# Weighted one-hot flags by scalar_tensor_tensor instead of tensor_scalar on VectorE

**Trace summary.** How to read it: one execution, slowest core, us unless ns; L and a number is a source line. 1 busy time by engine, 2 the same in 40 slices (tenths; PEclk the granted TensorE clock), 3 DMA queues, 4 the chain that set the end, 5 groups by cost and what they waited for, 6 DMA issues and landing times. The chain is left out here.

```text
span 4114.9 us, 115055 instructions
## 1 busy us (share of the span) xinstructions
PE 3386.4 (82%) x24310; PEld 3078.9 (75%) x24311; DVE 3344.9 (81%) x11630; ACT 2818.9 (69%) x5830; POOL 3050.5 (74%) x3131
## 2 busy tenths in 40 slices
PE   6877777777777777778773999999999999999983
PEld 5766666666666666666663998998899899898882
DVE  5888877887787787878878888888888888888887
ACT  4655555555555555555554998999899899888872
POOL 6777777777777777777764777777777777777775
PEclk8999999999999999999995999999999999999995
DMA  7322222222222222222221222222222222222222
GB/s 159 67 60 60 60 60 60 60 59 59 59 60 60 60 59 60 59 60 59 60 62 47 61 59 57 59 59 60 59 59 60 57 60 60 59 60 59 59 55 56
DMA packets 224590, 253.42 MB, mean 62 GB/s; under 512 B 100945, under 2 KB 173650, under 8 KB 224258
## 3 DMA queue, kind: packets, MB, share of 16 engines
q0 software_dynamic: 99264, 211.16, 21.4%
q1 hardware_dynamic: 124994, 39.31, 4.1%
HBM read 238.61 MB, written 14.02 MB: 61 GB/s over the span
## 5 line engine op out<-in xcount | busy, mean ns | idle before, releaser
L539 POOL DMA_INDIRECT rows<-hi_rows,idx_g x1664 | 1585.2, 953 | 507.2 <-issue 490.8
L539 POOL DMA_INDIRECT rows<-x_rows,idx_g x1412 | 1381.5, 978 | 444.3 <-issue 414.5
L803 PE MATMUL psU<-x_parts,picks 128*128 128x256 f32 x9800 | 1257.0, 283 | 73.3 <-DVE picks L1442 58.6
L803 PEld LDWEIGHTS psU<-x_parts,picks 128*128 128x128 f32 x9800 | 1182.2, 189 | 77.9 <-issue 58.8
L951 ACT ACTIVATE picks<-picks,one_col 128x512 fp32r<-128x512 f32 x1200 | 773.8, 708 | 0.0
L657 PE MATMUL psU<-rows,ident 128*128 128x272 f32 x1664 | 493.7, 420 | 307.3 <-DMA rows<-hi_rows,idx_g 261.6
L1448 DVE TENSOR_SCALAR S<-psC,neg_local_g,weight_g 128x128 f32<-128x128 f32 x1680 | 677.0, 404 | 1.4 <-PE psP L784 0.9
L1469 DVE TENSOR_TENSOR hj<-hj,psP 128x129 f32 x1664 | 472.3, 284 | 247.7 <-PE psP L784 213.0
L784 PE MATMUL psP<-rows,S 128*128 x3328 | 567.9, 306 | 116.7 <-SPq L448 60.2
L710 PE MATMUL psP<-rows,S 128*128 128x136 f32 x3328 | 531.0, 297 | 136.6 <-DVE acc L1225 120.2
L784 PEld LDWEIGHTS psP<-rows,S 128*128 128x128 f32 x3328 | 471.2, 195 | 192.7 <-issue 164.2
(11 more groups left out here) (175 smaller groups left out, 3332.9 us busy)
## 6 DMA issues: line engine op xcount, KB each, us to landing
rows<-hi_rows,idx_g POOLq DMA_INDIRECT x1664
rows<-x_rows,idx_g POOLq DMA_INDIRECT x1412
starts<-starts_flat SPq DMA_DIRECT2D x832, 8.0 KB
starts<-starts_flat SPq DMA_DIRECT2D x832, 0.1 KB
ST<-edge_rows SPq DMA_DIRECT2D x50, 256.0 KB
through<-through_flat SPq DMA_DIRECT2D x208, 0.5 KB
hi_rows<-rows SPq DMA_DIRECT2D x12, 272.0 KB, 4.0
x_rows<-x_sb SPq DMA_DIRECT2D x7, 448.0 KB, 3.0
```

What stands on the lines that cost most here:

```text
L539: pool.indirect_dma_start(rows[:, slot(G) + k, 0:width], None, table, bass.IndirectOffsetOnAxis(ap=idx_g[:, slot(G) // K if rnd == 0 else ...
L803: mm = pe.matmul(U[:, e, :], picks[:, t % OHS, e * P:e * P + P], x1_parts_r[:, t, :, :].rearrange("p h c -> p (h c)"), start=(t == 0 and e ...
```

**Starting point.**

| | before |
|---|---|
| median of 3 runs | 4120.07 us (4117.74 to 4120.76) |
| the profiled execution | 4116.66 us, span 4114.9 us |
| TensorE busy | 3386.4 us (82%) |
| VectorE busy | 3344.9 us (81%) |
| ScalarE busy | 2818.9 us (69%) |
| GpSimd busy | 3050.5 us (74%) |
| stretch 2800 to 3400 us: TensorE / VectorE / ScalarE / GpSimd busy | 566.5 / 510.8 / 547.4 / 457.1 us |
| granted TensorE clock in that stretch | 1.00 of full speed |

**Task.**

```python
def _L1_gnn_ref(features, edge_weights, edges):
    msgs = features[src] * edge_weights[:, None]
    enhanced = jax.ops.segment_sum(msgs, tgt, num_segments=n_nodes)
    counts = jax.ops.segment_sum(edge_weights, tgt, num_segments=n_nodes)
    ...
x = _layernorm(x + _L0_gnn_ref(x, L0_gnn_w1, L0_gnn_w2, L0_gnn_a, src, dst), axis=-1)
x = _layernorm(x + _L1_gnn_ref(x, edge_weight, edge_index_t), axis=-1)
```

**Patch.** Each of the 1,680 flag matrices is computed as (column number equals the edge's target) times (weight). Before, the target and the weight are both per-partition scalars of one `tensor_scalar`. After, the target stays a per-partition scalar of a `scalar_tensor_tensor`, and the weight is its second tensor, one element per partition repeated 128 times by a stride of zero. Input from PSUM, output, waits and order are the same.

```diff
-                op = dve.tensor_scalar(S[:, slot(G) + k, :], psC[:, 0:P], neg_local_g[:, parity(G), k:k + 1],
-                                       weight_g[:, parity(G), k:k + 1], ALU.is_equal, ALU.mult)
+                op = dve.scalar_tensor_tensor(out=S[:, slot(G) + k, :], in0=psC[:, 0:P], scalar=neg_local_g[:, parity(G), k:k + 1],
+                                              in1=weight_g[:, parity(G), k:k + 1].to_broadcast([P, P]), op0=ALU.is_equal, op1=ALU.mult)
```

**Forecast.** The prediction took GpSimd's gathers to bound the second layer, with TensorE nearly as full. From 4120 us it subtracted 2 us of TensorE's waits to get 4118 us, 8 times in 10 between 4098 and 4129 us.

**After the run.** Slower: a run takes 0.82% more time than it did.

The changed kernel took 4154.29 us (median of 6 runs, 4149.62 to 4156.42), the kernel before 4119.93 us (median of 6 on the same chip, 4117.74 to 4121.49). The ratio is 1.0082, with a 95% interval of 1.0069 to 1.0095: 34.4 us slower. The profiled execution of the changed kernel has a span of 4153.4 us.

What follows compares the result with a forecast made beforehand.

Steps and rivals of the forecast that it cites:

- GpSimd sets the pace of the second layer: From 2300 to 3950 us, 1287 gathers of 978 ns with 392.2 us between them make 1651 us, the whole stretch.
- VectorE's saving would come back as idle time: Nearly all of 59 us over 1680 flags returns as idle time ahead of L1469, where VectorE already waits 189.4 us.
- The 65% of the chain of waits: In the second layer's chain of waits, gathers and the time between them hold 65%, the flags 0.7%.
- the flag would take 369 ns: Each VectorE flag falls from 404 ns to 369 ns, as one scalar_tensor_tensor of that kind and size took; 35 ns saved.
- The small gain forecast on TensorE's waits: TensorE's 20.1 us of waits for flags could shrink by 6 us, most becoming waits for rows; 2 us counted.
- the gathers don't run faster: GpSimd's second-layer gathers gain no speed, so most of TensorE's 6 us turn into waits for rows, leaving 2 us.
- The rival for "slower": SBUF reads or picks shifted into more gathers: 15 ns for each of 1680 flags, 25 us, 4145 us; slower's chance 0.15.

**Why the prediction was wrong.**

The main cause of the measured outcome (4154.3 us after 4119.9, 0.8% slower): VectorE's picks collide with GpSimd's gathers, and the shorter flag moved the picks, by 60 ns, to where more of them do. A pick is the one-hot matrix that VectorE makes right behind every flag of some batches; a gather is the indirect DMA by which GpSimd fetches the rows of one step. The share of gathers that start while a pick runs rose from 27 to 37%, and the 1412 gathers of the second layer, which set its pace, went from 978 to 1004 ns, together 35.8 us longer beside a loss of 34.4 us. The experiments show it in both directions. With the flags left in their old form but made equally short (344 ns, by a constant in place of the weight) the kernel took 4156.6 us; with the new form kept and one single-column operation put ahead of each pick, so that the old rhythm came back, it took 4116.0 us; and with other picks, equally long for VectorE but without effect on the gathers (944 ns), old and new flags took 4073.5 and 4072.0 us.

Point by point:

- That GpSimd sets the pace of the second layer, and that VectorE's saving would come back as idle time, was right. VectorE worked 101.9 us less on the flags and stood idle 115 us more ahead of its adds (362.3 us, before 247.7, whole span). The 65% of the chain of waits that was put down to the gathers and the time between them is a little high: of the 18.9% called issue, 14.8% stands ahead of a gather, so they hold 61%.
- That the flag would take 369 ns was too long: it took 343. The 369 ns were those of an instruction whose inputs both come from SBUF, while the flag's first input is in PSUM; that this is the reason was not tested. The zero-stride tensor cost nothing (343 ns with it, 344 ns without it and with a constant in its place), and the whole saving comes from the second pointer scalar, 60 ns. For TensorE's waits the error is small; what 35 ns instead of 60 would have done to the collisions no run shows.
- The small gain forecast on TensorE's waits was there. TensorE waited 10.2 us for flags, where it had waited 20.1: with 60 ns in place of 35 the forecast's own working gives 10 us less. Its waits for the adds, from 15.0 to 9.0 us, were left at nothing in the sum. As forecast, the gain turned into waiting for rows; those waits grew by 28.6 us, far more.
- The step that failed is the sentence that "the gathers don't run faster", used as if they could not run slower either. The sum took the mean of 978 ns for a property of the gather. It was 945 ns and 33 ns of collisions, as the spread hinted before the change (median 947, maximum 1266 ns), and this second part hangs on when VectorE does what. A term for it was missing from the sum, put at nothing: it measured +36 us.
- The rival for "slower" named two ways, the new form's read from SBUF or picks shifted into more gathers, at 15 ns for each of 1680 flags, 25 us, 4145 us. The first way was refuted, the second is what happened, at 25 ns for each of 1412 gathers. It was given a chance of 0.15, with no reason for the 15 ns, and the range ended at 4129 us, below the price of this rival. The range should have held it, since the pacing instruction was already seen to vary with something.

Why a step (add, flag and pick) of 0.86 us is worse than one of 0.92 us is only partly shown. A gather of 0.945 us begins 1.25 us after the one before. What a pick does to a gather that started free depends on when the pick begins (2300 to 3950 us, kernel before): in the gather's first 0.3 us nothing happens; from 0.34 to 0.50 us into it the gather takes 0.979 us on average (235 gathers); from 0.52 to 0.65 us into it the pick itself takes 0.60 us and the gather stays at 0.943 (63 gathers). A gather that starts just inside a pick is held up at once, and meets the next pick one step later. In the changed kernel a gather that began 0.08 us behind a pick's start met the next pick 0.78 us into it; that pick took its usual 0.47 us, and the gather was held up again, to 1.37 us. With the longer step the next pick begins at 0.84 us, and it is the pick that waits: 0.63 us, and the gather takes 1.22 us. That case in the kernel before (start us, length us, engine and line):

```profile
3009.64 0.48 DVE L1442 TENSOR_SCALAR picks<-weighted,node_id 128x512 fp32r<-128x512 f32 x1
3009.72 1.22 POOL L539 DMA_INDIRECT rows<-x_rows,idx_g  x1 [0.31 <-issue]
...
3010.56 0.63 DVE L1442 TENSOR_SCALAR picks<-weighted,node_id 128x512 fp32r<-128x512 f32 x1
```

There were 67 gathers of 1.25 us or more, where there had been 1. That accounts for the worst of them. The share of gathers that start inside a pick does not follow from the rhythm alone: with the picks that don't collide it was 33% with the old flags and 35% with the new (438 of 1323 and 467 of 1322 gathers), where the real picks gave 27 and 37%. So collisions also decide where the next gather falls. The gather behind a lengthened one (0.975 us or more) started inside a pick in 3% of the cases before (9 of 282) and in 23% after (84 of 368); why so, I can't derive from the two periods. That VectorE's run of picks is itself released by the rows that the gathers bring, so that the phase between the two repeats, is an argument and was not tested.

**What to carry to other kernels.**

When the engine that sets the pace shows a spread in the length of one and the same instruction, find out what the long ones overlap with before changing anything else: that engine may not be independent of the others, and work taken off an engine that isn't the bottleneck can then make it slower. Here saving 102 us of VectorE time cost 34 us, and spending some of it again on a useless column won it back. The larger gain lies in taking the collision away (46 us with the other picks, though these left half of the columns out, so that a usable form is still to be found). A tuned rhythm is the weaker remedy, for 60 ns moved it here, and another edit may move it again.

**What the runs showed of the hardware.**

- A second pointer scalar costs a 128x128 tensor_scalar from PSUM 60 ns (404 with two, 344 with one and a constant). A zero-stride second tensor in its place costs nothing (343 ns).
- A gather by indirect DMA takes GpSimd 945 ns undisturbed, and up to 1389 ns when picks (tensor_scalar, 512 fp32 columns, SBUF to SBUF, 478 ns) run at its start or begin some 0.34 to 0.50 us into it (979 ns on average for the latter alone). A scalar_tensor_tensor of the same length (472 ns, 256 columns) with one tensor in SBUF and one in PSUM does not disturb it (944 ns).
- The collision is mutual. Picks that began 0.52 to 0.65 us into a gather took 0.60 us on average and left the gather at 0.943 us; picks that began in its first 0.3 us took 0.47 to 0.48 us and left it at 0.944 us.
- The shorter flag brings the pick behind it forward by 60 ns (0.32 to 0.26 us), but not the add behind it (0.38 us in both). What an instruction's length is worth depends on the one behind it.
